# Second recurrence: VectorE's order of work, with the experts' second layer two steps behind the first

### What is the reference?

```python
x = x + gru(cond, x)             # recurrence over 256 steps, 8 sequences, width 256
x = x + minimal_lstm(x, cond)    # closed form with cumulative sums
x = x + cell(x, Wk, Wr)          # second recurrence:
#   f, o, g = split(x_t @ Wk + h @ Wr)
#   c = c * sigmoid(f) + (1 - sigmoid(f)) * tanh(g);  h = sigmoid(o) * tanh(c)
x = x + experts(x, cond)         # shared network + 4 masked experts, routed by means over time:
#   out += w[e] * mask[e] * (gelu(x @ ew1[e] + eb1[e]) @ ew2[e] + eb2[e]), hidden width 1024
```

### Which lines change?

`hidden_high` of the step before moves from the end of the step to behind the cell scan; `hidden_low` of the step before moves from between the two gate sums to behind the low half of the new hidden state. The rare pieces are gathered in `spare_work`, called behind both gate sums and ahead of the scan, and spread over the steps. The second layer of a step's blocks runs two steps later instead of one, with a wait for the accumulator's rows, and finished rows are evicted a further step behind that.

```diff
         def finished_at(t):
-            return [(q, m) for q, m, f in blocks_at(t - 1) if f == FC - 1]
+            return [(q, m) for q, m, f in blocks_at(t - 3) if f == FC - 1]
...
-                if t > FIRST_UP:
-                    pe.wait_ge(gl_ready, ups(t - 1))
-                    for j, (q, m, f) in enumerate(blocks_at(t - 1)):
-                        last = down(t - 1, j, q, m, f, x3_of(t - 1))
+                if t > FIRST_UP + 1:
+                    pe.wait_ge(gl_ready, ups(t - 2))
+                    for j, (q, m, f) in enumerate(blocks_at(t - 2)):
+                        if f == 0:
+                            after(pe, y_ready, q - 1)
+                        last = down(t - 2, j, q, m, f, x3_of(t - 2))
                     last.then_inc(down_done, 1)
...
-            def step2(t, between):
+            def step2(t, spare):
                 dve.wait_ge(fg_psum, t + 1)
                 shares(fg_sum, FG).then_inc(fg_ready, 1)
-                between()
                 dve.wait_ge(o_psum, t + 1)
                 shares(o_sum, O).then_inc(o_ready, 1)
+                spare()
                 dve.wait_ge(fg_tanh, t + 1)
                 nc.vector.tensor_tensor_scan(flat3(cells), flat3(cell_mul), flat3(cell_add), 0.0,
                                              ALU.mult, ALU.add).then_inc(c_ready, 1)
+                if t > FIRST_UP:
+                    hidden_high(t - 1)
...
                 nc.vector.tensor_tensor(halves(hl_), h, halves(hh_), ALU.subtract).then_inc(s_lo_ready, 1)
-                if u == CH - 1:
-                    xs = X[:, :, (t - u) * B:(t + 1) * B]
-                    nc.vector.scalar_tensor_tensor(xs, h32, 0.5, xs, ALU.mult, ALU.add).then_inc(x3_added, CH)
-                if u == 0 and t >= CH:
-                    x3_low(t - CH)
-                ahead = t - u + 2 * CH
-                if u == 4 and ahead < T:
-                    x2_low(ahead)
+                if t > FIRST_UP:
+                    hidden_low(t - 1)
...
+            SUMS_AT = (2, 4, 5)
+            def spare_work(t):
+                u, ahead = t % CH, t - t % CH + 2 * CH
+                if t < N_TILES - 1:
+                    weigh_hidden((t + 1) * TS, (t + 2) * TS)
+                if u == 0 and t >= CH:
+                    add_states(t - CH)
+                if u == 1 and t >= CH:
+                    x3_low(t - 1 - CH)
+                if u == 6 and ahead < T:
+                    x2_low(ahead)
+                if t >= TS and t % TS in SUMS_AT:
+                    stretch_sums((t // TS - 1) * TS, (SUMS_AT.index(t % TS),))
+                finished_rows(t)
...
             for t in range(T):
-                more = (t + 1) * TS, (t + 2) * TS
+                step2(t, lambda: spare_work(t))
                 if t < N_TILES - 1:
-                    step2(t, lambda: weigh_hidden(*more))
                     if t == N_TILES - 3:
                         add_decay(T - CH)
-                    add_hidden(*more)
-                elif t <= FIRST_UP:
-                    step2(t, nothing)
-                else:
-                    step2(t, lambda: hidden_low(t - 1))
+                    add_hidden((t + 1) * TS, (t + 2) * TS)
...
-                if t >= FIRST_UP:
-                    hidden_high(t)
-                i, n = divmod(t - TS - 1, TS)
-                if i >= 0 and n < len(stretches):
-                    stretch_sums(i * TS, (n,))
-                if t > FIRST_UP:
-                    finished_rows(t)
             def tail_blocks(t):
-                if t <= LAST_UP:
-                    hidden_high(t)
-                    hidden_low(t)
+                if t <= LAST_UP + 1:
+                    hidden_high(t - 1)
+                    hidden_low(t - 1)
                 finished_rows(t)
...
-            for s in range(2, LAST_UP - T + 2):
+            for s in range(2, LAST_UP - T + 4):
                 tail_blocks(T + s)
```

More of the change, by code:

```diff
@@ L544, in _ @@
                     step3(t)
-            for t in range(T, LAST_UP + 2):
+            for t in range(T, LAST_UP + 3):
                 step3(t)
@@ L988, in x2_low, with add_states @@
                     .then_inc(x2_parts, CH)
-            nothing = lambda: None
-            def step2(t, between):
+            def add_states(t):
+                xs = X[:, :, t * B:t * B + CC]
+                nc.vector.scalar_tensor_tensor(xs, h32, 0.5, xs, ALU.mult, ALU.add).then_inc(x3_added, CH)
+            def step2(t, spare):
                 c, u = chunk_at(t)
@@ L1045, in finished_rows @@
                     i = NETS[q][0]
-                    dve.wait_ge(down_done, ups(t - 1))
+                    dve.wait_ge(down_done, ups(t - 3))
                     src, bias = bank[5 + q % 2][:, 0:D], eb2b[:, m, :]
@@ L1078, in _ @@
                     dve.wait_ge(in_eb2, 16)
-                if t >= FIRST_UP:
-                    hidden_high(t)
-                i, n = divmod(t - TS - 1, TS)
-                if i >= 0 and n < len(stretches):
-                    stretch_sums(i * TS, (n,))
-                if t > FIRST_UP:
-                    finished_rows(t)
             def tail_blocks(t):
-                if t <= LAST_UP:
-                    hidden_high(t)
-                    hidden_low(t)
+                if t <= LAST_UP + 1:
+                    hidden_high(t - 1)
+                    hidden_low(t - 1)
                 finished_rows(t)
-            hidden_low(T - 1)
+            add_states(T - CH)
             dve.wait_ge(x3_added, T)
```

### What does the profiler show before the change?

How to read it: one execution, slowest core, us unless ns; L and a number is a source line. 1 busy time by engine, 2 the same in 40 slices (tenths; PEclk the granted TensorE clock), 3 DMA queues, 4 the chain that set the end, 5 groups by cost and what they waited for, 6 DMA issues and landing times.

```text
span 1269.9 us, 59079 instructions
## 1 busy us (share of the span) xinstructions
PE 1129.8 (89%) x24226; PEld 1004.1 (79%) x24226; DVE 1001.3 (79%) x5063; ACT 646.6 (51%) x3070; POOL 28.5 (2%) x44
## 2 busy tenths in 40 slices
PE   5888888888888888885499999999999999999975
PEld 5777777777777777774488888898888899999864
DVE  5688888888888888888877777777787777777767
ACT  3444444444444444443466666666666666666621
POOL 0000000000000000000000000000000000000044
PEclk8555555555555555555599999999999999999977
DMA  5110000000000000000000000000000000000002
GB/s 184 28 27 12 25 25 25 25 13 24 25 25 25 14 23 25 25 11 23 2 3 3 4 3 3 3 3 3 3 3 3 3 3 3 3 4 3 3 10 59
DMA packets 10081, 22.48 MB, mean 18 GB/s; under 512 B 1976, under 2 KB 4160, under 8 KB 9920
## 3 DMA queue, kind: packets, MB, share of 16 engines
q1 hardware_dynamic: 9920, 20.22, 5.4%
HBM read 18.12 MB, written 2.10 MB: 16 GB/s over the span
## 4 chain that ended last, share of the span: by engine, by line
PE 46%; DVE 32%; ACT 15%; issue 5%; DMA 0%; SPq 0%; DVEq 0%; ACTq 0%
PE bank L334 24%; PE bank L312 7%; ACT early L681 7%; PE bank L502 6%; DVE early L1039 5%; PE bank L493 4%; DVE early L1033 4%; DVE stage L1008 4%; DVE hs L756 4%; ACT pre L612 3%; DVE fg_sum L998 3%; ACT stage L660 2%; PE bank L463 2%; PE bank L457 2%; DVE o_sum L998 1%
## 5 line engine op out<-in xcount | busy, mean ns | idle before, releaser
L502 PE MATMUL bank<-Sh,early 128*128 128x256 f16 x1136 | 239.1, 280 | 25.3 <-DVE early L1039 23.4
L493 PE MATMUL bank<-early,Sh 128*128 128x128 f16 x2272 | 238.7, 223 | 0.0
L334 PE MATMUL bank<-hs,early 128*128 128x8 f16 x4096 | 187.3, 169 | 53.9 <-DVE hs L756 51.3
L334 PEld LDWEIGHTS bank<-hs,early 128*128 128x128 f16 x4096 | 149.2, 105 | 94.2 <-DVE hs L756 90.0
L493 PE MATMUL bank<-early,Sl 128*128 128x128 f16 x1136 | 209.0, 223 | 0.0
L681 ACT ACTIVATE early<-bank,eb1s 128x128 f32<-128x128 f32 x568 | 170.0, 355 | 38.7 <-PE bank L493 38.4
L493 PEld LDWEIGHTS bank<-early,Sh 128*128 128x128 f16 x2272 | 186.0, 99 | 0.5
L457 PE MATMUL bank<-h_parts,Sl 128*128 128x8 f16 x3072 | 152.3, 167 | 20.6 <-DVE h_parts L1012 19.7
L457 PEld LDWEIGHTS bank<-h_parts,Sl 128*128 128x128 f16 x3072 | 120.5, 97 | 56.7 <-DVE h_parts L1012 50.7
L502 PE MATMUL bank<-Sl,early 128*128 128x256 f16 x568 | 158.3, 279 | 0.0
L653 ACT ACTIVATE stage<-fg_sum 128x32 f32<-128x32 f32 x256 | 59.3, 232 | 189.9 <-DVE fg_sum L998 189.9
(11 more groups left out here) (151 smaller groups left out, 2387.4 us busy)
## 6 DMA issues: line engine op xcount, KB each, us to landing
stage<-in_split SPq DMA_DIRECT2D x32, 384.0 KB, 3.2
X<-in_xT SPq DMA_DIRECT2D x4, 512.0 KB, 8.5
out<-rows_last SPq DMA_DIRECT2D x16, 128.0 KB, 2.4
pre<-in_w SPq DMA_DIRECT2D x1, 768.0 KB, 4.3
pre<-in_c SPq DMA_DIRECT2D x1, 768.0 KB, 6.7
pre<-in_u SPq DMA_DIRECT2D x1, 768.0 KB, 7.4
early<-in_eb SPq DMA_DIRECT2D x1, 640.0 KB, 3.9
stage<-in_split SPq DMA_DIRECT2D x1, 256.0 KB, 3.4
```

Source lines behind the costliest of these rows:

```text
L334: last = nc.tensor.matmul(psum[:, m, :], w[:, gate, k, m * P:(m + 1) * P], a[:, k * B:(k + 1) * B], start=False, stop=False, skip_group_ch ...
L493: last = nc.tensor.matmul(out_, w[:, m, cols], x[:, h, k, :], start=k == 0 and n == 0, stop=k == K - 1 and n == 2)
L502: last = nc.tensor.matmul(acc, part[:, t % 2, j, :], w[:, m, f * D:(f + 1) * D], start=f == 0 and n == 0, stop=False, skip_group_check=True)
```

### How long did it take before?

| | us |
|---|---|
| median of 3 runs | 1270.44 |
| profiled execution, its own time | 1271.96 |
| its span | 1269.9 |
| PE matmul busy | 1129.8 (89%) |
| PE weight load busy | 1004.1 (79%) |
| DVE busy | 1001.3 (79%) |
| ACT busy | 646.6 (51%) |
| hidden_high, DVE L1033, 256 instructions | 81.4 busy, mean 318 ns |
| hidden_low, DVE L1039, 256 instructions | 116.1 busy, mean 454 ns |

### Did it help?

The kernel now needs 1.8% less time.

The changed kernel takes 1246.74 us, the median of 4 runs (1246.16 to 1247.55), against 1271.27 us of the kernel before (4 runs): a ratio of 0.9815, 95% interval 0.9803 to 0.9826, so 24.5 us less. The profiled execution took 1246.16 us, with a span of 1244.1 us.

The account below looks back on a forecast made before the run. The prediction took the cell chain, about 2.1 to 2.15 us a step, as the bound, with TensorE limiting heavy steps. Terms of 20, 4 and about 1 us summed to 25 us, 1270.4 to 1245 us, range 1231 to 1259.

Parts of the forecast that it names:

- The cast fits into the 0.30 us behind the scan: Second recurrence: VectorE's cast, about 0.3 us, moves into the 0.30 us in which VectorE waits for the cell's tanh.
- The second layer's wait goes: TensorE's 22.6 us of idle weight queue at the second layer goes, since its values are a step older.
- The rare pieces fit at the gates' sums: Rare pieces move to where ScalarE works on the gates; most were expected to fit there; no separate size given.
- 144 steps of two blocks, 20 us: Second recurrence: 144 steps with two expert blocks go from 2.29 to 2.15 us each, 20 us in all.
- 95 steps of tiles with 40 blocks, 4 us: TensorE limits heavy steps (2.8 us, an estimate), the chain light ones (2.2); 2.50 us against 2.54, 4 us in all.
- The start and the tail give about 1 us together: Steps before the expert layer and the tail together gain about 1 us.
- The way to the other side: Cast and rare pieces don't fit, delaying scan and hidden state 0.2 us in most steps; three-block steps unbalanced; 1280 us; slower: 0.06.

### Why the prediction of 1245 us was right in its total, and wrong in some of its terms

The main cause of the 24.5 us: VectorE's cast of the expert values left the place ahead of the gates' sum, which lies on the chain from one hidden state to the next, for the 0.30 us behind the scan in which VectorE only waited for ScalarE's tanh. Two pairs of kernels show it. In one, the rare pieces stand at the end of the step and the low halves behind the hidden state: with the cast also ahead of the sum it took 1279.85 us, with the cast behind the scan 1246.4 us. In the other, the low halves stand between the two gate sums as before: with only the second layer moved the loop (steps 17 to 255) took 566.9 us, with the cast also behind the scan 540.9 us, 26.0 us less; this pair also differs in the low halves and finished rows, which come a step later.

Before the change the cast cost more than its length. It stood at the head of VectorE's queue and waited for the GELU of its own step (34.9 of the 39.5 us that VectorE stood idle ahead of it from 700 to 1160 us; 0.3 us after). In 7 of the 10 steps of a two-block tile where nothing stood between the cast and the sum, the sum still started 0.92 us after the hidden state, as after the change (1.04 us in the other three); a finished row behind the cast made that 1.18 us, and a row and a sum over time 1.38 us. How much of the gain is the cast's wait for the GELU and how much its length is not separated by any run. No kernel had the cast behind the scan with the second layer one step behind either, so whether the gain needs the later second layer is not shown.

The loop's parts, one after another, in us of the profiled executions:

| kernel | loop | mean time, hidden state to gates' sum, steps 33 to 96 |
|---|---|---|
| before | 566.3 | 1.05 |
| second layer two steps behind | 566.9 | 1.05 |
| and cast behind the scan, low halves a step older | 540.9 | 0.93 |
| and low halves behind the hidden state | 549.6 | 1.00 |
| and rare pieces at the sums (the change) | 547.8 | 0.96 |

The new place of the low halves, behind the hidden state, takes back 8.7 us of what the cast gives; the prediction had no price for it.

Point by point:

- **The cast fits into the 0.30 us behind the scan: right.** Before and after, the hidden state comes 0.59 us after the scan (means over steps 33 to 96), with the cast in between or not. The Trainium skill, "PSUM — Partial Sum Buffer", section "Engine vs sequencer instructions", says that VectorE's queue is strictly first in, first out; the traces agree: the sum starts 0.93 us after the hidden state with only the low halves ahead of it, and 1.26 us after it with the low halves, an added state and a finished row. So what a piece costs depends on where it stands in the queue.
- **The second layer's wait goes (22.6 us of TensorE's idle time in 480 us): right, but worth nothing in the loop by itself.** With this part alone the idle time at the second layer fell to 7.6 us, and the wait for the hidden state rose from 28.5 to 45.6 us; the loop took 566.9 us against 566.3. The prediction counted the wait's removal among what brings the loop's gain. The Trainium skill, "Perfetto Trace Analysis", section "Optimization Strategy", advises to look for the gaps on the engine and for what blocks it; this trace agrees only in part, since the gap named was not the one whose end set the step.
- **The rare pieces fit at the gates' sums: right for most, and worth little.** With them back at the end of the step the loop took 549.6 us against 547.8, and the kernel 1246.4 us against 1246.74. Beside the low halves they do not fit: moved alone, they made the kernel slower, 1289.82 us against 1269.0, about half of it (10.6 us) by the later low halves of the tile's input.
- **144 steps of two blocks, 20 us: mis-sized, about 12.5 us.** The step of 2.15 us came true, but not in all of them. The means are 2.27 us before and 2.19 us after in most of these tiles (2.36 and 2.20 in the first). The prediction took 2.29 and 2.15. In the changed kernel each tile begins with a step of 2.57 us and has another of 2.32; the first waits for the low halves of the tile's input, put a step later by the new order. With the rare pieces back at the end of the step, and these low halves in their old steps, that first step took 2.18 us in these tiles.
- **95 steps of tiles with 40 blocks, 4 us: about 6 us.** The forecast of a heavy and a light step (2.8 and 2.2 us) was met with 2.76 and 2.16 us; the means went from 2.53 to 2.47 and 2.45.
- **The start and the tail give about 1 us together: wrong, 7.3 us.** This is the step that failed most: it put the tail at next to nothing without a reason. The start lost 0.7 us and the tail (from step 255 on) gained 8.0 us. With the second layer two steps behind, TensorE has work of a step whose GELU is long done while ScalarE computes the routing's exponential and then loads a table (1.28 us) for the next GELU; before, it stood idle 2.2 us there, still at the lower granted clock. Put back to one step behind in the tail alone, the tail took 62.5 us against 57.6. Made alone in the kernel before, the later second layer took the tail from 65.6 to 56.7 us.

So 24 us in the loop and 1 us outside it were forecast, and 18.5 and 7.3 us came: the terms' errors cancelled, and that the total came within 2 us was luck. Of the tail's gain 4.9 us are shown in the changed kernel itself; why its tail with the second layer one step behind is still 3.1 us shorter than that of the kernel before stays open. Most of it lies behind the routing weights (45.6 us before, 43.3 us in that kernel).

The way to the other side, that cast and rare pieces would not fit and the kernel take 1280 us, did not happen here, though two kernels with other places show that it is near: 1279.85 us with cast, low halves and rare pieces all ahead of the sum, and 1289.82 us with the rare pieces beside the low halves at the sums and all else as before.

### What carries over to other kernels?

In a recurrence, list for the side engine each place in a step where it waits for another engine, with its length, and put into each a piece of side work that fits and whose input is already there: here 0.46 us ahead of the gates' sum and 0.32 us ahead of the scan (each seen where that place was left free), and 0.30 us behind the scan. A kernel that gives each place its own piece (low halves between the sums, cast behind the scan, rare pieces ahead of the sum) took 1239.41 us, 7 us less than the change. A piece that has to wait for its input holds up all that stands behind it on its engine. A wait that the trace shows is worth only what is left once the next one in the step takes over, so test such a part alone; and count what a deeper pipeline does where the loop ends, as it gave at least 4.9 of the 24.5 us here.

### What did the runs show of the hardware?

The granted clock of the first recurrence was 0.50 before and 1.00 after, in parts of the kernel that the change leaves alone, and no time hung on it. The windows from 100 to 600 us, of the kernel before and then after (busy time and count of PE, PEld, DVE, ACT, POOL, then the clock):

```profile
100.00:600.00 500.00, 430.70 (x10108) 380.55 (x10105) 420.52 (x2332) 212.60 (x1002) 0.00 (x0) 0.50 0.08 22
```

```profile
100.00:600.00 500.00, 430.45 (x10098) 380.48 (x10098) 420.45 (x2330) 212.89 (x1001) 0.00 (x0) 1.00 0.08 22
```

Nearly the same number of matmuls ran in the same time, and a matmul of 8 columns took 169 ns in both pages. The kernel before also took as long with a low mean clock over the whole run as with a high one (1266.73 us at 0.748, 1267.05 us at 0.991). In the tail the clock does cost: 18 matmuls of the first layer took 1.92 us on the chain at 0.50 and 1.00 us at 1.00.

VectorE's instructions overlap in the trace: one of 0.42 us on 256 columns is followed by the next after 0.33 us. What fits into a gap is told by the distances of starts, not by the sum of lengths.
